# Moving the weighing of the values behind the first half of v, in the steps of a fused attention and MLP layer

### What does this kernel compute?

```python
q = (x @ Wq.T + bq).reshape(B, S, H, D)      # H = 16, D = 32; k and v likewise
q, k = _apply_rope(q, cos, sin), _apply_rope(k, cos, sin)
qk = jnp.einsum('bshd,bstd->bsht', q, k) / jnp.sqrt(jnp.float32(D))
att = jax.nn.softmax(qk, axis=-1)
out = jnp.einsum('bsht,bstd->bshd', att, v)
out = jnp.swapaxes(out, 1, 2).reshape(B, S, E)
...
x = _layernorm(x + attention(x))
g, u = (xf @ gate_w.T) * gate_s, (xf @ up_w.T) * up_s
x = _layernorm(x + (silu(g) * u) @ down_w.T * down_s)
```

### Which lines change?

In `step`, TensorE's order after Q2 was weighing, scoring, first half of v; it is scoring, first half of v, weighing. The waits for the weighing's inputs stand ahead of the last matmul of the first half of v, for which `project_v` takes the argument `ahead`; those for scoring stay ahead of Q2's last. ScalarE takes the high part of the heads after the spreading of k and the exponent (also in the written-out step 3), and VectorE takes the low part of the heads after the sums of the probabilities and the second sum of q and k, with these two also exchanged.

```diff
--- before.py
+++ after.py
@@ -675,7 +675,7 @@
                                  k == 0 and q in (Q1, Q2, Q5), k == KH - 1, ahead if k == KH - 1 else None)
                 last.then_inc(qk_done[q], 1)
 
-            def project_v(m, t):
+            def project_v(m, t, ahead=None):
                 pe.wait_ge(a_hi_done, 2 * m + t + 1)
                 pe.wait_ge(a_lo_done, 2 * m + t + 1)
                 at_least(pe, v_biased, 2 * (m - 1) + t + 1)
@@ -689,7 +689,7 @@
                         pe.wait_ge(wv_hi_done, k + 1)
                         pe.wait_ge(wv_lo_done, k + 1)
                     last = three(ps_x[BANK_Y if t else BANK_W][:, :], hi[:, t, k], lo[:, t, k], wv_hi[:, k], wv_lo[:, k],
-                                 k == 0, k == KE - 1)
+                                 k == 0, k == KE - 1, ahead if k == KE - 1 else None)
                 last.then_inc(v_done, 1)
 
             def project_heads(m, t):
@@ -752,16 +752,12 @@
                 last.then_inc(scores_done, 1)
 
             def step(u):
-                def small_inputs():
-                    inputs_of_av(u - 2)
-                    inputs_of_score(u - 1)
-
                 last = isinstance(u, int) and u == UNITS - 1
                 block_of_qk(Q1, u)
-                block_of_qk(Q2, u, small_inputs)
+                block_of_qk(Q2, u, lambda: inputs_of_score(u - 1))
+                score(u - 1)
+                project_v(u, 0, lambda: inputs_of_av(u - 2))
                 weigh_values(u - 2)
-                score(u - 1)
-                project_v(u, 0)
                 block_of_qk(Q6, u)
                 project_v(u, 1)
                 block_of_qk(Q7, u)
@@ -1096,9 +1092,9 @@
                 ending = isinstance(u, int) and u == UNITS - 1
                 high_of_sum(u, Q3)
                 top_of_slab(u - 1)
-                high_of_heads(u - 2)
                 spread_k(u, 0)
                 exponent(u - 1)
+                high_of_heads(u - 2)
                 if not ending:
                     high_of_tile(u + 1, 0)
                     high_of_sum(u + 1, Q6)
@@ -1161,9 +1157,9 @@
             step_three = OPENING - 1
             high_of_sum(step_three, Q3)
             top_of_slab(2)
-            high_of_heads(1)
             spread_k(3, 0)
             exponent(2)
+            high_of_heads(1)
             high_of_tile(4, 0)
             high_of_sum(4, Q6)
             normalise_x1(0)
@@ -1686,12 +1682,12 @@
                 aggregate(u - 3)
                 k_of_first(u)
                 turn_k(u, 0)
-                low_of_heads(u - 2)
                 subtract_top(u - 1)
                 shift_of(u - 3)
                 add_v_bias(u, 0)
+                sums_of_prob(u - 1)
                 second_sum_of_qk(u)
-                sums_of_prob(u - 1)
+                low_of_heads(u - 2)
                 scale_prob(u - 1)
                 add_v_bias(u, 1)
                 third_sum_of_qk(u)
```

### What does the profiler show before the change?

How to read it: one execution, slowest core, us unless ns; L and a number is a source line. 1 busy time by engine, 2 the same in 40 slices (tenths; PEclk the granted TensorE clock), 3 DMA queues, 4 the chain that set the end, 5 groups by cost and what they waited for, 6 DMA issues and landing times.

```text
span 1707.9 us, 40884 instructions
## 1 busy us (share of the span) xinstructions
PE 1658.1 (97%) x14946; PEld 1357.6 (79%) x14946; DVE 1321.2 (77%) x1936; ACT 983.1 (58%) x1585; POOL 641.5 (38%) x707
## 2 busy tenths in 40 slices
PE   6789999999999999998999999999999999999997
PEld 4578888888888888886788888888888888888886
DVE  6669999999999999997767676666676766767656
ACT  4556666666666666665545554555555545556454
POOL 7557666676666676662101101102011020110112
PEclk8989999999999999999999999999999999999999
DMA  6258878777777778788762544526535345354351
GB/s 204 65 139 197 183 171 188 182 168 185 174 184 189 170 179 182 174 182 212 232 202 85 184 155 139 166 92 196 174 107 180 111 153 168 97 193 144 100 182 65
DMA packets 438708, 275.53 MB, mean 161 GB/s; under 512 B 257280, under 2 KB 377216, under 8 KB 438656
## 3 DMA queue, kind: packets, MB, share of 16 engines
q1 hardware_dynamic: 438512, 274.61, 59.1%
q10 hardware_dynamic: 144, 0.26, 0.0%
HBM read 181.74 MB, written 93.06 MB: 161 GB/s over the span
## 4 chain that ended last, share of the span: by engine, by line
PE 93%; DVE 3%; issue 2%; POOL 1%; ACT 1%; DMA 0%; SPq 0%; POOLq 0%; DVEq 0%; ACTq 0%
PE ps_x L636 13%; PE ps_x L640 12%; PE ps_x L637 12%; PE ps_s L868 9%; PE ps_s L873 9%; PE ps_x L868 7%; PE ps_x L873 7%; PE ps_x L879 5%; PE ps_x L883 5%; PE ps_s L748 3%; PE ps_a L735 2%; PE ps_a L883 2%; PE ps_a L879 2%; PE ps_s L879 2%; PE ps_s L883 2%
## 5 line engine op out<-in xcount | busy, mean ns | idle before, releaser
L868 PE MATMUL ps_s<-x_hi,slot 128*128 128x512 f32 x672 | 264.2, 393 | 0.4
L873 PE MATMUL ps_s<-x_lo,slot 128*128 128x512 f32 x672 | 261.8, 390 | 0.0
L1495 POOL TENSOR_TENSOR z<-z,xr 128x512 f32<-128x512 f32 x60 | 77.3, 1314 | 480.7 <-DVE z L1850 480.7
L868 PE MATMUL ps_x<-x_hi,slot 128*128 128x512 f32 x560 | 219.1, 391 | 2.5 <-DVE x_lo L1836 1.1
L873 PE MATMUL ps_x<-x_lo,slot 128*128 128x512 f32 x560 | 218.0, 389 | 0.0
L1048 ACT ACTIVATE kX<-kT 32x512 f32<-32x512 f32 x256 | 161.3, 630 | 62.9 <-DVE kT L1601 49.4
L1781 DVE TENSOR_TENSOR hid<-ps_s,hid 128x512 f32<-128x512 f32 x88 | 60.8, 691 | 122.6 <-ACT hid L1192 122.6
L868 PEld LDWEIGHTS ps_s<-x_hi,slot 128*128 128x128 f32 x672 | 126.1, 188 | 34.7 <-ACT u L1223 4.2
L873 PEld LDWEIGHTS ps_s<-x_lo,slot 128*128 128x128 f32 x672 | 126.2, 188 | 25.3
L1340 POOL TENSOR_TENSOR s_lo<-x_sum,s_hi 128x256 fp32r<-128x256 f32 x128 | 94.7, 742 | 129.1 <-ACT s_hi L1040 129.1
L879 PE MATMUL ps_x<-wd,h 128*128 128x512 f32 x352 | 137.2, 390 | 0.2 <-DVE h L1822 0.2
(11 more groups left out here) (161 smaller groups left out, 4410.4 us busy)
## 6 DMA issues: line engine op xcount, KB each, us to landing
slot<-gu_hi SPq DMA_DIRECT2D x88, 896.0 KB, 5.1
xc<-x_cols SPq DMA_DIRECT2D x32, 512.0 KB, 3.8
v_rows<-v_in SPq DMA_DIRECT2D x32, 512.0 KB, 2.8
v<-v_rows SPq DMA_DIRECT2D x32, 512.0 KB, 5.2
res<-x_rows SPq DMA_DIRECT2D x64, 256.0 KB, 3.8
x_rows<-x_out SPq DMA_DIRECT2D x32, 512.0 KB, 3.8
x_cols<-x_turn SPq DMA_DIRECT2D x128, 128.0 KB, 2.5
raw<-x_cols SPq DMA_DIRECT2D x64, 256.0 KB, 5.2
```

What stands on the lines that cost most here:

```text
L868: pe.matmul(out[:, :], slot[:, WEIGHTS[i], cols], x_hi[:, i, k], start=start, stop=False, skip_group_check=True)
L873: last = pe.matmul(out[:, :], slot[:, WEIGHTS[i], cols], x_lo[:, i, k], start=False, stop=stop, skip_group_check=True)
L1495: pool.tensor_tensor(z[:, h, r], z[:, h, r], rows_of_x1(n, h)[:, r], ALU.add).then_inc(z_added[h], 1)
```

### How fast was the old version?

| | |
|---|---|
| time, median of 3 runs (lowest to highest) | 1709.64 us (1708.56 to 1712.25) |
| the profiled execution: time, span | 1709.7 us, 1707.9 us |
| busy share of the span: TensorE matmul, weight load, VectorE, ScalarE, GpSimd | 97%, 79%, 77%, 58%, 38% |
| stretch 500.00 to 523.50 us (about one step): TensorE, VectorE, ScalarE, GpSimd busy | 23.50, 21.60, 15.38, 15.97 us |
| mean granted TensorE clock, as a share of full speed | 0.989 |
| chain that ended last | TensorE 93%, VectorE 3%, issue 2% |

### What did the forecast say?

The prediction took TensorE to bound the attention's steps: 0.33 us more in each of 29 steps makes 9.6 us, less 1 us for the attention's edges, giving 1718.2 us, range 1711.5 to 1722.5.

### Did it help?

New time over old: 1.0074, so slower.

| | before | changed |
|---|---|---|
| time, median of 4 runs (lowest to highest) | 1710.64 us (1708.56 to 1712.25) | 1723.38 us (1720.72 to 1725.04) |
| ratio (95% interval) | | 1.0074 (1.0055 to 1.0092) |
| span of the profiled execution | 1707.9 us | 1718.9 us |
| second scoring, the first between full matmuls, to the last (TensorE, starts) | 64.27 to 796.94: 732.67 us | 61.52 to 808.40: 746.88 us |
| mean distance of two scorings, step 4 to step 31 | 23.57 us | 24.04 us |

A forecast was written before the change was run, and what follows sets the result against it.

The forecast's parts named there:

- TensorE sets the pace and no wait pays the cost back: Attention steps 3 to 31: TensorE busy all 23.50 us of a stretch, with almost no waits to absorb the added time.
- wait of 2.75 us near the attention's end: Way to not slower: the earlier exponent saves this wait; with a cheap boundary about 1709.7 us; same 0.14, faster 0.06.
- the later split of the heads: In the attention's steps: heads' split 3 to 4 us later, but the projection needing it starts over 1 us behind it.
- The cost of a step: Small rows apart on TensorE: 4.39 us against 4.06, so 0.33 us more a step, 9.6 us over 29 steps.
- a boundary of only about 0.1 us: Way to not slower: small-row boundary costs about 0.1 us; with the wait saved about 1709.7 us; same 0.14, faster 0.06.
- The 1 us taken off for the edges of the attention: At the attention's edges, where TensorE does wait: 1 us subtracted from the forecast loss.

### Why was the forecast right in direction and too small?

**The main cause.** TensorE bounds the steps of the attention, and the change puts the 128 small weighing matmuls alone between full 128x512 matmuls, where they used to touch the 128 small scoring matmuls. Each step then pays a second entry into small matmuls and a second exit. The mean distance of two scorings rose from 23.57 to 24.04 us, and over the 27 distances from step 4 to step 31 that is 12.6 us, beside a measured loss of 12.7 us (1710.64 to 1723.38 us). That the two figures are so close is in part chance, since step 3 and the two ends of the attention moved as well (below). With TensorE's order alone put back, the kernel took 1709.42 us, and its step 23.57 us. With scoring first and weighing right behind it the step was 23.61 us and the time 1713.11 us. With the weighing cut in two lone rows it was 24.48 us and the time 1733.26 us.

**That TensorE sets the pace and no wait pays the cost back: right.** In the stretch 250 to 490 us TensorE is busy for 240.00 of 240 us before and 239.98 after. The exponent comes 1.45 us earlier behind Q2 (6.45 us after the start of Q2's last matmul before, 5.00 after), and nothing on TensorE had waited for it. The wait of 2.75 us near the attention's end, which the forecast named as the way to no loss, is 2.75 us after the change too.

**That the later split of the heads does no harm: right, with more room than forecast.** The split moved by more than the forecast's 3 to 4 us: its low part ends 10.02 us after the start of Q2's last matmul, against 3.93 us before. In a step of the changed kernel it ends at 523.49 us and the projection that reads it starts at 525.49, so 2.0 us are left. This hangs on the new orders of ScalarE and VectorE. With those put back alone, a step took 26.86 us and the kernel 1800.35 us.

**The cost of a step, forecast as 0.33 us: the term that was too small.** It measured 0.47 us. The forecast read the entry and the exit off the opening, where scoring alone took 2.33 us (2.35 in the changed steps), but it borrowed the exit of the weighing from the scoring: 0.26 us from the end of the small record to the second full matmul. The opening couldn't show the weighing's own exit, as TensorE waits behind it there:

```profile
78.24 0.47 PE L636 MATMUL ps_x<-wb_hi,a_hi 128*128 128x512 f32 x1 [1.17 <-DVE qk_in L1562]
```

Behind the weighing the exit is 0.33 us (519.91 to 520.24 in a step of the changed kernel), so the lone weighing takes 2.13 us and not 2.06. That is half of the missing 0.14 us. The scoring's 0.02 us and rounding make 0.03 us of the rest, and the full matmuls behind the second small row, for which the forecast had no term, make about as much (2.30 us for ten of them, against 2.27 further on). The forecast's other way to no loss, a boundary of only about 0.1 us, holds for the entry alone: into the weighing it is 0.32 us, 0.09 above an ordinary distance, and the exit costs the rest. Over 29 steps the 0.14 us are 4 us.

**The 1 us taken off for the edges of the attention: the wrong way.** On the whole the edges cost time: 2.4 us in step 3, less 0.8 us elsewhere. VectorE's new order puts the second sum of q and k behind the sums of the probabilities, and so behind the exponent. In step 3 ScalarE comes late (it stands idle for 7.53 us there, and for 7.68 us before the change), the exponent is done at 110.2 us, and TensorE waits 5.40 us for the second sum. Before, the same step had no such wait but a pause of 2.85 us, so TensorE stands idle for 2.55 us more. After the wait the granted clock was 0.50 for 5.8 us, which is the lower level, 1.2 GHz of 2.4, and full matmuls started 0.43 us apart and not 0.23:

```profile
107.30:112.70 5.40, 0.01 (x1) 0.02 (x1) 3.74 (x6) 5.35 (x10) 3.56 (x6) 0.91 1.13 245
112.70:118.50 5.80, 5.79 (x14) 4.54 (x15) 5.80 (x9) 0.67 (x1) 5.72 (x8) 0.50 1.01 154
```

(These are stretches of the changed kernel: from and to, length, busy time of TensorE's matmuls, its loads, VectorE, ScalarE and GpSimd, then the granted clock, the DMA share and GB/s. In the first one TensorE is idle.) The lower clock is not what changed, though. The kernel before had it too, behind its pause:

```profile
104.40:110.60 6.20, 6.20 (x55) 4.87 (x56) 1.27 (x3) 3.97 (x8) 4.67 (x6) 0.50 0.46 130
```

Step 3 grew by 2.4 us in all, from 29.94 to 32.37 us, which is the size of the longer idle time. With VectorE's old order of the two sums in step 3 alone the wait was 1.45 us and the step 29.34 us. Most of that shortening came from the clock, which stayed at 1.00 there, and the idle time of the step was still 4.41 us.

**How the parts add up.** From the second scoring of the kernel (in step 2, the first one between full matmuls) to the last, the profile of the changed kernel is 14.2 us longer: 12.6 in the steady steps, 2.4 in step 3, and 0.8 less in the other two distances. The kernel before has a pause of 1.61 us ("issue") inside the scoring of step 31, and the changed one has none there. The span is only 11.0 us longer, as that execution came to its second scoring 2.75 us sooner and was 0.46 us shorter behind the last. In the seven profiles of this study the second scoring starts between 61.5 and 65.5 us without regard to what was changed, so single profiles differ by a few us from there.

**What stays open.** The small matmuls differ from the full ones in the tile (64x32 and 128x128) and in the number format (plain f32 and fp32r). The runs show that a seam between the two kinds costs, and that one between two small kinds doesn't. Which of the two differences makes the cost wasn't tried. Why the exit behind the weighing takes longer than the one behind the scoring isn't shown either, and neither is what TensorE's pauses and ScalarE's idle time of 7.5 us in step 3 come from.

### What carries over to other kernels?

On an engine that is busy all the time, the same instructions in another order aren't free: keep matmuls of one kind (tile shape and number format) together, and count the changes of kind in the inner step (here each further lone row of small matmuls cost 0.44 to 0.47 us of a 23.6 us step). Read the price of a seam from the distances of starts on both of its sides, for the very kind of work that will stand there. An order that fits the steady step has to be looked at again in the first one, where another engine may be late.

### What did the runs show of the hardware?

- At a seam between full 128x128 matmuls (fp32r) and small 64x32 ones (f32) no weight load ran ahead: the loads stood idle for 0.35 us at the entry and 0.15 us at the exit of the weighing, and the same again (0.37 and 0.18 us) at the second half of a weighing cut in two. A lone row of 64 small matmuls and one of 128 pay the same.
- Two small rows that write different banks (scoring and weighing) overlap at their seam in either order: together they took 3.60 us with weighing first and 3.64 us with scoring first, against 4.03 us when apart (4.48 us less two ordinary distances, 0.45 us).
- TensorE's pause of about 2.8 us in the first pass of its loop moved with the order: inside the scoring when that came second (2.85 us, and 2.80 us with the order put back), inside the weighing when that came second (2.68 us), and gone from both in the profile of the changed kernel, where the wait of 5.40 us follows. With VectorE's old order of the two sums in step 3 a pause of 2.27 us stood ahead of the first head projection. In step 31, which is written out behind the loop, there were such pauses too: 1.61 us in the scoring before, 1.97 us with the order put back, 2.32 us in the weighing when that came second, and none in the changed kernel.
- The same full matmuls started 0.23 us apart at a granted clock of 1.00 and 0.43 us apart at 0.50. In step 3 the lower level came behind an idle time of TensorE of 2.85 us (before) and of 5.40 us (changed). It didn't come there in the run with waits and pauses of 1.45 and 2.27 us.
